# Cross-attention with a 4-bit-quantized feed-forward layer: other lanes, other chunk sizes of w3, and another order of loads and instructions

**Profile.** The page is one execution under the profiler, slowest core; times in us unless marked ns, Lnnn a source line. Parts: engine busy times, 40 slices in busy tenths (PEclk is TensorE's granted clock), DMA queues, the critical chain, the costliest instruction groups (busy, mean ns, idle before and its releaser), DMA issues.

```text
span 219.5 us, 3222 instructions; the slowest of 8 cores (215.6 to 219.5 us)
## 1 busy us (share of the span) xinstructions
PE 199.2 (91%) x986; PEld 119.1 (54%) x986; DVE 200.2 (91%) x355; ACT 193.2 (88%) x437; POOL 16.6 (8%) x19
## 2 busy tenths in 40 slices
PE   0397999899999986999999999999899999999993
PEld 0142544444645633555555464545554557999992
DVE  1959799999999969999999999989999999999980
ACT  7697699899999997999999999999999999982501
POOL 1000021200220100020020202200100010000000
PEclk9999999999999999999999999999999999999999
DMA  7999979979970299093790730745000000000001
GB/s 184 178 284 347 292 243 233 252 219 251 277 237 21 60 205 304 7 270 115 248 324 1 246 142 0 194 188 191 3 0 0 3 0 3 0 3 0 0 3 48
DMA packets 7024, 30.61 MB, mean 139 GB/s; under 512 B 992, under 2 KB 1632, under 8 KB 4576
## 3 DMA queue, kind: packets, MB, share of 16 engines
q1 hardware_dynamic: 7008, 30.41, 46.9%
HBM read 30.15 MB, written 0.26 MB: 139 GB/s over the span
## 4 chain that ended last, share of the span: by engine, by line
PE 50%; ACT 19%; DMA 14%; DVE 7%; issue 6%; SPq 2%; ACTq 0%; DVEq 0%
DMA slab<-in_slabs 11%; PE proj_ps L569 10%; PE code_ps L529 7%; PE attn_ps L607 6%; ACT mask_counts L733 5%; ACT chain_counts L764 4%; PE proj_ps L649 3%; PE attn_ps L664 3%; DMA w_nat<-in_wff 3%; PE turn_ps L649 3%; PE s_ps L649 3%; ACT w_nat L717 3%; PE s_ps L588 2%; PE turn_ps L503 2%; PE wT_ps L503 2%
## 5 line engine op out<-in xcount | busy, mean ns | idle before, releaser
L529 PE MATMUL code_ps<-masks,ident_s 128*128 128x512 f16 x270 | 66.3, 390 | 9.3 <-DVE masks L947 9.3
L733 ACT ACTIVATE mask_counts<-w_nat 128x1024 int16<-128x1024 f32 x63 | 64.0, 1072 | 3.8 <-DVE w_nat L939 2.4
L764 ACT ACTIVATE chain_counts<-w_nat 128x1024 int16<-128x1024 f32 (+2 forms) x56 | 53.3, 1011 | 1.9 <-DVE pos L985 1.3
L529 PEld LDWEIGHTS code_ps<-masks,ident_s 128*128 128x128 f16 x270 | 27.0, 100 | 44.2 <-issue 20.6
L569 PE MATMUL proj_ps<-slab,xT 128*128 128x512 f32 x64 | 30.3, 595 | 0.4 <-DMA slab<-in_slabs 0.4
L607 PE MATMUL attn_ps<-slab,ctx_sb 128*128 128x512 f32 x64 | 29.7, 594 | 0.2 <-ACT ctx_sb L845 0.2
L898 DVE TENSOR_REDUCE amax<-w_nat 128x16 f32<-128x1024 f32 (+2 forms) x17 | 19.8, 1171 | 8.8 <-DMA w_nat<-in_wff 8.8
L956 DVE TENSOR_SCALAR masks<-mask_counts 128x1024 int16<-128x1024 int16 x63 | 25.7, 414 | 1.9 <-PE code_ps L529 1.3
L1172 POOL TENSOR_TENSOR rq<-ssq,minus_half 128x4 f32<-128x4 f32 x10 | 14.4, 1441 | 138.0 <-DVE ssq L1041 106.0
L985 DVE TENSOR_SCALAR term<-chain_counts 128x1024 f32<-128x1024 int16 (+2 forms) x40 | 24.8, 642 | 0.0
L569 PEld LDWEIGHTS proj_ps<-slab,xT 128*128 128x128 f32 x64 | 11.6, 190 | 11.9 <-issue 10.3
(11 more groups left out here) (91 smaller groups left out, 321.0 us busy)
## 6 DMA issues: line engine op xcount, KB each, us to landing
slab<-in_slabs SPq DMA_DIRECT2D x19, 1024.0 KB, 7.6
w_nat<-in_wff SPq DMA_DIRECT2D x13, 512.0 KB, 8.0
w_nat<-in_wff SPq DMA_DIRECT2D x3, 480.0 KB, 9.6
slab<-in_slabs SPq DMA_DIRECT2D x4, 256.0 KB, 15.3
w_nat<-in_wff SPq DMA_DIRECT2D x1, 288.0 KB, 8.7
ctx_sb<-in_ctxT SPq DMA_DIRECT2D x1, 256.0 KB, 10.3
x_sb<-in_x SPq DMA_DIRECT2D x1, 256.0 KB, 13.8
out<-slab SPq DMA_DIRECT2D x1, 256.0 KB, 2.2
```

What stands on the lines that cost most here:

```text
L529: mm = pe.matmul(code_bank(a, h)[:, 0:hi - lo], ident_s[:, s, :], masks[:, n % MASK_RING, lo:hi], start=(i == 0), stop=(i == MASKS - 1 and ...
L733: act.activation(mask_counts[:, n % COUNT_RING, lo:chunk_cols(c)], chunk_ap(c)[:, lo:], ACT.Relu, bias=bias, scale=scale)\
L764: act.activation(chain_counts[:, n % CHAIN_RING, 0:chunk_cols(c)], chunk_ap(c), ACT.Relu, bias=bias, scale=scale)\
```

**Old kernel.**

| | us |
|---|---|
| median of 3 timed runs | 243.7 (220.8, 243.7, 244.06) |
| profiled execution, its own time | 221.43 |
| its span, slowest core (core 0) | 219.5 |
| spans of the 8 cores | 215.6 to 219.5 |
| PE (TensorE matmul) busy | 199.2 (91%) |
| DVE (VectorE) busy | 200.2 (91%) |
| ACT (ScalarE) busy | 193.2 (88%) |
| busy from 160 to 190 us: PE, DVE, ACT | 29.43, 29.55, 29.93 |
| busy from 200 to 210 us: PE, DVE, ACT | 10.00, 9.57, 3.35 |
| busy from 210 us to the end: PE, DVE, ACT | 6.04, 3.38, 1.03 |
| moved by DMA from 10 to 20 us | 291 GB/s |

**Reference program.**

```python
# 8 batch elements; x and ctx are 128 x 512, 32 query heads and 8 key heads of 128
def _xattn(h, ctx, mask, wq, wk, wv, wo, q_norm_w, k_norm_w):
    q = rmsnorm(heads(h @ wq.T), q_norm_w)
    k = rmsnorm(heads(ctx @ wk.T), k_norm_w)        # each key head serves 4 query heads
    v = heads(ctx @ wv.T)
    attn = softmax(q @ k.T / sqrt(128) + mask)
    return (attn @ v) @ wo.T

def nf4_quant_dequant(w):                            # blocks of 64 values
    absmax = max(abs(block)); normalized = block / where(absmax == 0, 1, absmax)
    return NF4_CODE[searchsorted(bounds, normalized)] * absmax   # 16 codes

def _ffn(x, w1, w2, w3):                             # w1, w2: 1376 x 512; w3: 512 x 1376
    dq1, dq2, dq3 = nf4_quant_dequant(w1), nf4_quant_dequant(w2), nf4_quant_dequant(w3)
    return (silu(x @ dq1.T) * (x @ dq2.T)) @ dq3.T

x = x + _xattn(layernorm(x), ctx, ...)
x = x + _ffn(layernorm(x), w1, w2, w3)
```

**Change tried.** The sizes of the w3 chunks, the members and the order of both lanes, the chunks that are scaled on ScalarE, the order of the loads and nearly all ticks of AT change; no function changes. Both versions use 823 ticks. Chunk 0 is still the first load; the two norm weights ("small", 0.5 KB each) and x (256 KB) come second and third, where they stood behind eleven other loads. "key_weight" (the product of the norm weights, on VectorE) has tick 2 and the first layer norm ticks 6, 10 and 26. The w3 chunk that stood second is loaded later.

```diff
-W3_BLOCKS = [15, 15, 16, 16, 15, 9]
+W3_BLOCKS = [15, 13, 15, 14, 16, 13]
...
-MASK_LANE = [0, 4, 6, 3, 5, 9, 2, 7, 14]
+MASK_LANE = [0, 4, 3, 5, 6, 7, 2, 10, 8]
-CHAIN_LANE = [1, 12, 13, 8, 10, 11, 15, 16]
+CHAIN_LANE = [1, 12, 14, 9, 11, 13, 15, 16]
...
-SCALE_ON_ACT = [1, 4, 8, 10, 11, 14, 15]
+SCALE_ON_ACT = [1, 4, 9, 10, 12, 13, 16]
...
-LOADS = [('chunk', 0), ('chunk', 11), ('chunk', 4), ('ctx', 0), ('first_slab', 0), ('chunk', 1), ('first_slab', 1),
-         ('chunk', 6), ('first_slab', 2), ('first_slab', 3), ('chunk', 5), ('slab', 1), ('x', 0), ('small', 0),
-         ('mask', 0), ('slab', 2), ('slab', 3), ('chunk', 3), ('slab', 4), ('chunk', 14), ('chunk', 16),
-         ('slab', 5), ('chunk', 13), ('slab', 6), ('chunk', 15), ('chunk', 12), ('slab', 7), ('chunk', 8),
-         ('slab', 8), ('chunk', 2), ('chunk', 9), ('slab', 9), ('slab', 10), ('slab', 11), ('slab', 12),
-         ('chunk', 10), ('chunk', 7), ('slab', 13), ('slab', 14), ('slab', 15), ('slab', 16), ('slab', 17),
+LOADS = [('chunk', 0), ('small', 0), ('x', 0), ('chunk', 4), ('ctx', 0), ('first_slab', 0), ('first_slab', 1), ('chunk',
+         1), ('chunk', 6), ('first_slab', 2), ('first_slab', 3), ('slab', 1), ('chunk', 3), ('mask', 0),
+         ('slab', 2), ('slab', 3), ('slab', 4), ('chunk', 5), ('chunk', 14), ('slab', 5), ('chunk', 11),
+         ('slab', 6), ('chunk', 12), ('chunk', 13), ('chunk', 16), ('slab', 7), ('chunk', 15), ('chunk', 8),
+         ('slab', 8), ('slab', 9), ('slab', 10), ('chunk', 7), ('slab', 11), ('slab', 12), ('chunk', 10),
+         ('chunk', 9), ('slab', 13), ('slab', 14), ('chunk', 2), ('slab', 15), ('slab', 16), ('slab', 17),
          ('slab', 18), ('slab', 19)]
...
-    "absmax": [1, 32, 304, 119, 17, 65, 57, 436, 238, 310, 412, 5, 208, 176, 145, 204, 156],
+    "absmax": [1, 37, 458, 77, 14, 127, 56, 358, 237, 428, 406, 162, 178, 193, 134, 233, 198],
...
-    "key_weight": [106],
+    "key_weight": [2],
...
-    "layer_norm": [[97, 98, 107], [687, 691, 708]],
+    "layer_norm": [[6, 10, 26], [688, 692, 707]],
...
-    "norm_act": [None, None, None, None, None, None, None, None, [387, 422, 450, 453], None, None, [192, 207, 211, 573], None,
-        None, None, [693, 701, 705, 709]],
+    "norm_act": [None, None, None, None, None, None, None, None, [333, 337, 374, 405], None, None, [185, 203, 208, 221], None,
+        None, None, [408, 443, 446, 708]],
...
-    "norm_dve": [4, 44, 319, 141, 27, 78, 74, 451, None, 325, 428, None, 229, 191, 162, None, 170],
+    "norm_dve": [5, 49, 473, 91, 27, 148, 71, 378, None, 444, 424, None, 249, 211, 155, None, 230],
...
-    "project_kv": [[34, 42, 47, 51], [77, 80, 85, 89], [104, 113, 117, 120], [134, 140, 143, 147]],
+    "project_kv": [[29, 32, 50, 53], [68, 73, 76, 78], [102, 106, 110, 114], [123, 125, 128, 133]],
...
-    "scale_act": [None, [111, 121], None, None, None, None, None, None, [720, 724]],
+    "scale_act": [None, [124, 129], None, None, None, None, None, [673, 680]],
...
-    "scale_dve": [[52, 54], None, [200, 202], [274, 276], [373, 376], [482, 484], [605, 608], [664, 667]],
+    "scale_dve": [[55, 61], None, [202, 207], [274, 281], [372, 376], [488, 491], [605, 608], None, [720, 723]],
...
-    "turn_w12": [[55, 66], [277, 267], [610, 622], [285, 295], [122, 129], [378, 388], [205, 213], [695, 683], [578, 587], [486,
-        493], [675, 666]],
+    "turn_w12": [[57, 66], [335, 326], [614, 622], [210, 218], [136, 149], [278, 287], [377, 387], [492, 503], [734, 743], [553,
+        565], [682, 691]],
...
-    "turn_w3": [[747, 762, 397], [413, 542, 506], [730, 771, 798], [788, 818, 819]],
+    "turn_w3": [[674, 666, 346], [722, 767, 750], [586, 796, 801], [791, 815, 816]],
...
-        710, 714, 716, 719, 722, 725, 728, 732], [735, 738, 739, 744, 748, 751, 754, 758, 761, 763, 766, 770,
-        776, 778, 781], [784, 785, 787, 793, 796, 797, 799, 803, 804, 806, 807, 809, 811, 813, 815]],
+        671, 669, 678, 675, 698, 704, 713, 717], [726, 728, 730, 733, 737, 739, 745, 742, 749, 754, 757, 761,
+        765, 769, 786], [772, 773, 776, 779, 783, 785, 790, 792, 795, 800, 802, 805, 808, 810, 812]],
...
```

More of the change, by code:

```diff
@@ L155 @@
          ('slab', 18), ('slab', 19)]
 AT = {
-    "absmax": [1, 32, 304, 119, 17, 65, 57, 436, 238, 310, 412, 5, 208, 176, 145, 204, 156],
-    "add_attention": [684],
+    "absmax": [1, 37, 458, 77, 14, 127, 56, 358, 237, 428, 406, 162, 178, 193, 134, 233, 198],
+    "add_attention": [685],
     "add_by_dma": [],
-    "add_eps_k": [82, 114],
-    "add_eps_q": [196, 231, 261, 366, 419, 479, 525, 603],
+    "add_eps_k": [80, 100],
+    "add_eps_q": [192, 224, 254, 371, 427, 477, 522, 583],
     "add_half": [],
-    "add_mask": [[9, 14, 18, 26, 29, 33, 40, 45], [58, 59, 62, 68, 75, 93, 96, 102], [124, 126, 152, 157, 160, 165, 182, 186],
[3 rows of a table removed]
@@ L167 @@
-    "chain": [[83, 88, 94, 101, 109, 112, 115, 123, 132, 137, 180, 184, 245, 251, 257], [263, 268, 271, 283, 291, 296, 298,
[5 rows of a table removed]
[L173 to L180, removed]
@@ L181 @@
-    "count_half": [],
[L182 to L190, removed]
-    "key_weight": [106],
-    "layer_norm": [[97, 98, 107], [687, 691, 708]],
[L193 to L197, removed]
@@ L198 @@
-    "max_scores": [219, 287, 340, 395, 461, 514, 571, 630],
-    "norm_act": [None, None, None, None, None, None, None, None, [387, 422, 450, 453], None, None, [192, 207, 211, 573], None,
-        None, None, [693, 701, 705, 709]],
-    "norm_dve": [4, 44, 319, 141, 27, 78, 74, 451, None, 325, 428, None, 229, 191, 162, None, 170],
+    "add_mask": [[11, 16, 21, 25, 36, 39, 42, 45], [59, 60, 83, 87, 92, 94, 97, 118], [141, 145, 151, 154, 157, 163, 179, 183],
[3 rows of a table added]
+    "chain": [[74, 81, 86, 95, 101, 111, 121, 115, 130, 172, 140, 175, 181, 261, 321], [267, 269, 291, 286, 289, 293, 304,
[5 rows of a table added]
@@ new lines @@
+    "copy_oT": [268, 322, 381, 442, 493, 555, 620, 665],
+    "copy_pT": [255, 312, 366, 423, 481, 538, 604, 656],
+    "copy_q": [180, 212, 240, 360, 414, 470, 513, 576],
+    "copy_qT": [191, 264, 318, 379, 433, 487, 549, 610],
+    "copy_v": [122, 138],
+    "count_chain": [[54, 58, 63, 72, 79, 88, 93], [258, 262, 270, 273, 277, 280, 299], [301, 305, 313, 319, 349, 354, 357], [450,
+        454, 457, 464, 475, 483, 489], [501, 506, 527, 531, 560, 563, 569], [589, 592, 596, 606, 644, 649, 653],
+        [714, 718, 721, 725, 732, 735, 748], [751, 755, 758, 760, 775, 777, 780]],
@@ new lines @@
+    "count_half": [],
+    "count_mask": [[7, 9, 15, 17, 23, 28, 30], [34, 38, 40, 46, 51, 84, 99], [104, 108, 112, 116, 144, 150, 156], [161, 164, 170,
+        174, 177, 196, 199], [234, 238, 250, 285, 309, 324, 327], [385, 388, 394, 397, 425, 429, 437], [496,
+        510, 533, 536, 541, 545, 551], [573, 601, 613, 623, 628, 631, 634], [658, 662, 667, 689, 695, 701, 705]],
+    "down": [[798, 803, 806], [807, 809, 811], [813, 814, 818], [820, 822, 823]],
+    "exp": [229, 290, 343, 400, 460, 520, 581, 638],
@@ new lines @@
+    "gate_or_up": [[[719, 724, 727, 731], [736, 740, 744, 747]], [[None, None, None, None, 752, 756, 759, 762], [None, None, None,
+        None, 764, 768, 771, 774]], [[None, None, None, None, None, None, None, None, 778, 781, 784], [None,
+        None, None, None, None, None, None, None, 787, 789, 793]]],
+    "hidden": [753, 782, 797],
+    "key_weight": [2],
+    "layer_norm": [[6, 10, 26], [688, 692, 707]],
+    "mask_of_one": [8, 41, 107, 166, 256, 403, 499, 603, 681],
+    "mask_of_pair": [[12, 18, 20, 24, 31, 33, 35], [44, 48, 52, 65, 69, 90, 105], [109, 113, 126, 147, 153, 158, 160], [169, 187,
+        190, 219, 225, 228, 246], [259, 265, 272, 295, 315, 329, 338], [411, 416, 420, 422, 434, 438, 448],
+        [502, 518, 539, 540, 547, 552, 557], [611, 612, 619, 633, 637, 646, 650], [683, 690, 694, 697, 703, 709,
+        711]],
@@ L202 @@
+    "max_scores": [222, 282, 339, 396, 455, 515, 574, 635],
+    "norm_act": [None, None, None, None, None, None, None, None, [333, 337, 374, 405], None, None, [185, 203, 208, 221], None,
+        None, None, [408, 443, 446, 708]],
+    "norm_dve": [5, 49, 473, 91, 27, 148, 71, 378, None, 444, 424, None, 249, 211, 155, None, 230],
     "norm_half": [],
-    "norm_k": [99, 128],
-    "norm_p": [241, 307, 356, 416, 475, 535, 586, 642],
-    "one_over_sum": [237, 303, 352, 410, 469, 533, 582, 640],
+    "norm_k": [98, 119],
@@ L206 @@
+    "norm_p": [242, 302, 356, 412, 471, 534, 594, 648],
+    "one_over_sum": [236, 297, 351, 409, 466, 529, 591, 645],
     "pair_half": [],
-    "project": [[279, 282, 286, 290], [333, 336, 339, 343], [390, 393, 398, 401], [452, 454, 457, 459], [513, 516, 521, 524],
-        [564, 567, 570, 572], [624, 627, 631, 634], [663, 668, 672, 678]],
-    "project_kv": [[34, 42, 47, 51], [77, 80, 85, 89], [104, 113, 117, 120], [134, 140, 143, 147]],
-    "queries": [[169, 173, 177, 179], [193, 195, 206, 209], [230, 236, 240, 243], [326, 345, 349, 351], [375, 381, 404, 407],
```

(41 more changed lines are left out.)

**Estimate beforehand.** All three compute engines full from 160 to 190 us, then PE alone up to the last w3 transpose at 213.47 us. 220.8 + 1 - 0.8 (start) + 0.5 (tail) gave about 221.5 us; range 217.5 to 245.

**Outcome.** Change in run time: +0.82%.

The kernel after is slower by a little: the ratio of its time to that of the kernel before is 1.0082, with a 95% interval of 1.0052 to 1.0113, that is about 1.8 us on 220.8 us. Its profiled execution took 222.33 us (221.43 us before), with a span of 220.5 us (219.5 us before).

What follows compares the result with a forecast made beforehand.

Steps and rivals of the forecast that it cites:

- That the end moves little, and to the slower side: Whole kernel: about 221.5 us against 220.8 us; chance of a time within 2% 0.70.
- the two terms of the start: Start of DVE: +1 us for the norm weights' landing, -0.8 us for fewer bytes ahead of chunk 4.
- That the amount of work stays: Whole kernel: nine mask chunks of 16 blocks and chain chunks summing to 118 blocks in both versions.
- The start, counted as 1 us of waiting for the weights less 0.8 us for a chunk that arrives earlier: Start of DVE: weights land near 6.5 us, scales could start at 5.7, +1 us; chunk 4 comes earlier, -0.8 us.
- the prediction's own account of what could make it wrong: Start and full stretch: weights landing near 9 us plus two more waits give 226 us; slower by over 2%, chance 0.16.
- the wait of 2.51 us at 16.81 us: Start of DVE: idle time put down to chunk 4 landing late, behind 480 KB of w3.
- x at the head, counted by its bytes alone: Load queue: 256 KB of x replace 480 KB of w3 ahead of chunk 4, part of the -0.8 us.
- The tail, ten groups of transposes instead of eight behind the second layer norm: Behind the second layer norm: two more groups at 0.44 us each, +0.9 us, counted as +0.5.
- the discount: Tail: the +0.9 us partly paid back before the second layer norm, where two fewer groups stand, leaving +0.5.
- That the new order in the full stretch could add waits: Full stretch: two more waits of 1 to 2 us, part of the 226 us case; slower by over 2%, chance 0.16.

**Why the prediction was right on the whole and wrong on the start.**

The main cause of the loss is the place of the two norm weights: 0.5 KB each, but 128 pieces of 4 bytes each, at the head of the load queue. With only these two loads and their product put back where they were, and everything else of the change kept, the mean core span (over the cores with a granted clock of at least 0.99) was 216.56 +- 0.21 us, against 218.35 +- 0.12 us for the change as it is and 217.0 us for the kernel before. The weights cost 1.8 us; without them the change is no slower than the kernel before, and perhaps 0.5 us faster (error 0.27 us).

Point by point:

- **That the end moves little, and to the slower side: right.** The prediction gave 221.5 us, 0.7 us more than before, and called a time within 2% the likeliest (0.70). Measured were 0.8% more (0.5 to 1.1%), about 1.8 us, more than twice the forecast; by mean core span it is 1.3 us. That the total came as near as it did owes something to luck, as the two terms of the start were both wrong.
- **That the amount of work stays: right.** PE (TensorE), DVE (VectorE) and ACT (ScalarE) are busy for 199.4, 200.1 and 193.3 us, against 199.2, 200.2 and 193.2.
- **The start, counted as 1 us of waiting for the weights less 0.8 us for a chunk that arrives earlier, +0.2 us in all: this step failed.** It went wrong in three ways.
  - It priced the weights as a wait of DVE, by their landing, an estimate of 6.5 us. On two of eight cores that wait did come, larger than estimated (4.19 and 3.78 us, the product at 9.6 us, as in the prediction's own account of what could make it wrong), yet removing it gained nothing: with the product and the first layer norm moved back and the loads left at the head, masks began at 8.03 us instead of 12.14 us on core 0, and the kernel took 219.39 +- 0.24 us, more and not less. DVE waited for the next chunks instead, and took up chunk 1 at 18.25 us in the mean, against 18.11 us with the wait. The work that was moved along is worth 0.7 to 0.8 us by other runs (below), so nothing of the 1.0 us more is a gain hidden by it, within the error of 0.3 us.
  - It put what the weights do to the loads behind them at nothing, and that is the cost. With the weights at the head the DMA engines moved 0.38 MB from 3 to 5.5 us in the mean of the eight cores, and 0.75 MB when the weights had been moved back; chunk 1 was taken up by DVE at 18.11 and at 16.61 us. On core 1, which never waited for the weights, it was 0.45 and 0.87 MB, with 284 and 32 packets under 512 bytes, and 18.31 and 16.32 us. Two more runs give the price of the loads by themselves: the kernel before with only the loads of weights and x moved to the head took 219.19 +- 0.29 us, 2.2 us more; and with these loads put back in the kernel after, beside the one that had only the early work put back, the time fell by 2.1 us. Both moves hold x as well as the weights.
  - It took the wait of 2.51 us at 16.81 us for one for chunk 4. Chunk 4 was taken up at 9.94 us without a wait, and the wait was for chunk 1. Ahead of chunk 1 the new order has 512 KB (x and the second part of the first slab) where the old one had the 480 KB of w3: 32 KB more, not 224 KB less. With x and the weights both put back there are 224 KB less, and chunk 1 was taken up at 16.13 us in the mean instead of 17.02 us. So 0.8 us was a fair price, for an order that the change does not have.
- **x at the head, counted by its bytes alone: an undervalued step.** With the weights out of the way, x at the head with an early layer norm is worth about 0.7 us (216.56 against 217.27 us with everything put back, error 0.32 us). The same work moved early, with the loads left alone, was worth 0.8 us in the kernel before (218.40 against 219.19 us, error 0.35 us). The likely reason is that the 1.6 us of layer norm leave the stretch where DVE is full for one where it would wait for a chunk; the prediction had no term for it.
- **The tail, ten groups of transposes instead of eight behind the second layer norm, counted as +0.9 us less 0.4: right in size, the discount by luck.** The stretch from the second layer norm's output to the last addition grew from 36.49 to 36.90 us on core 0, and by about as much on all others. The prediction took its discount for work saved ahead of this stretch, but it is the stretch itself that grew by only 0.4 us. An extra group is paid in full there (two groups done twice over in the kernel before made it 37.36 us). What came back is, by the trace, a wait of 0.45 us of PE for ACT's copy of the last transposes (214.69 us in the kernel before), which is gone, as PE has other products to do meanwhile; no run isolates it, and smaller shifts, such as products that begin 2.98 instead of 2.77 us behind the norm, are not told apart.
- **That the new order in the full stretch could add waits: none shows.** All that the change holds beside the start left 217.27 +- 0.23 us, 0.2 us over the kernel before (error 0.28 us), tail included.

The sum by measured parts, in mean core spans: weights +1.8, x and the early layer norm -0.7, all the rest +0.2, together +1.3 us. That it comes out is no check, as each part is the difference of two neighbours in one row of four kernels (218.35, 216.56, 217.27, 217.04 us); the parts have errors of 0.25 to 0.3 us each, and the first spans two sets of runs. The interval of the ratio, 1.15 to 2.5 us, covers the 1.3. Not told apart for certain is how the 1.8 us of the weights divide between the slower loads and the wait on two cores, as the run that moved back the weights' load moved back the product too; the run that removed the wait with the loads left in place, and moved the layer norm with it, speaks for the loads. Nor did any run move x's load to the head without the early layer norm and without the weights.

The Trainium skill, page "DMA: Bandwidth & Descriptors", section "Specifications", gives 512 bytes as the least transfer for full rate. The trace agrees that the rate falls (97 against 365 GB/s from 4 to 5 us on core 1), and no run here shows by what mechanism. The same page of the Trainium skill, section "Rules for kernel authors", says that a strided or non-contiguous last dimension becomes one descriptor for each element and is to be made contiguous. The count of 284 small packets in 2.5 us, against 32 without the two loads, fits with one for each of their 256 elements.

**What to carry to other kernels.**

A load of a few hundred bytes that is scattered as one element for each partition is not small: put it where the load queue has slack, and judge its place by what the loads behind it do, not by whether anyone waits for it. A wait at the very start is no loss if the same engine would wait for the next load anyway; work that can be done in that wait should be put there. Look at more than the slowest core: a stall that shows on two of eight cores, and whose removal lets no later chunk start earlier, is not the cause of a loss that the others have too. And when a wait is to be priced, look up in the order of instructions which load it is for.

**What the runs showed of the hardware that was not expected.**

- Two loads of 128 times 4 bytes, issued at 1.16 and 1.63 us at the head of the queue, held down what the DMA engines moved between 4 and 5 us to 11 to 124 GB/s on the eight cores, against 279 to 365 GB/s with these loads moved back. The busy share of the DMA engines doesn't tell the two apart for certain: it was 0.13 to 0.58 against 0.95 to 1.39, but with the same loads at the head and only DVE's early work moved back core 6 had a share of 1.35 at 58 GB/s.
- The same 0.5 KB load, issued at the same time, took 8.0 and 7.9 us from issue to landing on cores 0 and 4 of the kernel after, and 4.0 to 4.9 us on the other six; in the kernel before with the new start it took 4.0 to 4.6 us on all eight.
- The stretch bound by TensorE behind the second layer norm is 36.48 or 36.49 us on all eight cores of the kernel before and 36.85 to 36.92 us on those of the kernel after, while the time up to it varies by 3.8 us between the cores of one execution (176.27 to 180.04 us before): a change of 0.4 us in the one can be read from a single trace, in the other it can't.
